# Causal masking of the attention probabilities by a select on GpSimd, with the query columns ordered token by position

**Profile.** One profiled execution on the slowest core, in us unless ns is written; L12 is line 12 of the kernel. 1 busy time (PEld: TensorE's weight loads), 2 busy tenths in 40 slices (PEclk: granted clock), 3 DMA queues, 4 the chain that ended last, 5 costly groups with the idle time before them and its releaser, 6 DMA issues. The chain is left out here.

```text
span 789.2 us, 13119 instructions
## 1 busy us (share of the span) xinstructions
PE 571.9 (72%) x4130; PEld 384.9 (49%) x4130; DVE 461.7 (58%) x1695; ACT 307.0 (39%) x529; POOL 265.9 (34%) x361
## 2 busy tenths in 40 slices
PE   6668237766077399998999899899625168999960
PEld 3337236766033145554545455444415168888860
DVE  5867753333653568886868688775226833344435
ACT  3131003333044057674656567556301034333322
POOL 2140406654455212221222124113024045566632
PEclk9799557898567579998989899999855579999995
DMA  5000701111237703333333332422227011111113
GB/s 170 0 1 0 281 14 41 42 43 46 66 56 168 119 17 72 91 100 98 81 90 86 95 100 71 100 74 72 61 101 259 0 32 41 42 42 45 42 47 140
DMA packets 89780, 60.05 MB, mean 76 GB/s; under 512 B 73585, under 2 KB 74610, under 8 KB 87826
## 3 DMA queue, kind: packets, MB, share of 16 engines
q1 hardware_dynamic: 85746, 51.09, 23.8%
q0 software_dynamic: 3968, 8.13, 3.7%
HBM read 38.49 MB, written 20.71 MB: 75 GB/s over the span
## 5 line engine op out<-in xcount | busy, mean ns | idle before, releaser
L1270 DVE CUSTOM_DVE_ANT_1 banks<-banks,a_mask 128x480 f32<-128x480 f32 (+14 forms) x480 | 191.0, 458 | 41.2 <-PE banks L1437 40.7
L1362 ACT ACTIVATE a_prob_<-banks 128x1024 f32<-128x1024 f32 (+1 forms) x192 | 163.0, 881 | 129.3 <-PE banks L1459 129.2
L1455 PE MATMUL banks<-a_q_u_,a_k_x_ 75*128 75x512 bf16 (+1 forms) x352 | 104.9, 377 | 22.2 <-DMA a_q_u_<-scratch_m_rows 22.0
L862 PE MATMUL banks<-f_hgt,f_w_now 128*112 128x128 f32 (+1 forms) x808 | 106.0, 285 | 14.8 <-ACT f_w_now L768 11.8
L1437 PE MATMUL banks<-a_k_u_,a_q_u_ 72*128 72x512 bf16 (+15 forms) x512 | 106.2, 310 | 3.8 <-DVE a_neg_max_ L1270 1.7
L862 PEld LDWEIGHTS banks<-f_hgt,f_w_now 128*112 128x112 f32 (+1 forms) x808 | 98.6, 189 | 18.4 <-ACT f_hgt L752 9.7
L1471 PE MATMUL banks<-a_prob_,a_v_g_ 128*32 128x512 f32 (+3 forms) x1024 | 95.5, 469 | 0.1
L1148 POOL TENSOR_SCALAR a_k_x_<-a_k_u_ 72x512 bf16<-72x512 bf16 x32 | 34.9, 1090 | 152.9 <-PE banks L1459 152.8
L1437 PEld LDWEIGHTS banks<-a_k_u_,a_q_u_ 72*128 72x128 bf16 x512 | 59.6, 149 | 53.3 <-DVE a_neg_max_ L1270 30.6
L535 POOL DMA_INDIRECT scratch_back_rows<-f_y,f_home x62 | 61.1, 986 | 65.6 <-DVE f_y L702 36.9
L529 POOL DMA_INDIRECT f_hg<-scratch_h_rows,f_source x62 | 60.2, 972 | 66.6 <-DVE f_home L665 48.0
(11 more groups left out here) (195 smaller groups left out, 687.1 us busy)
## 6 DMA issues: line engine op xcount, KB each, us to landing
a_q_u_<-scratch_q_parts SPq DMA_DIRECT2D x16, 576.0 KB
scratch_o_rows<-a_o_sb_ SPq DMA_DIRECT2D x32, 256.0 KB, 2.1
w<-in_w SPq DMA_DIRECT2D x2, 2048.0 KB, 10.1
w<-in_w SPq DMA_DIRECT2D x2, 1792.0 KB, 9.8
scratch_q_parts<-a_part_ SPq DMA_DIRECT2D x24, 128.0 KB
a_k_u_<-scratch_k_parts SPq DMA_DIRECT2D x48, 48.0 KB
scratch_h_rows<-f_h SPq DMA_DIRECT2D x8, 256.0 KB, 3.3
a_o_b_<-scratch_o_rows SPq DMA_DIRECT2D x8, 256.0 KB, 3.5
```

The lines of the kernel that those rows point to most:

```text
L862: last = nc.tensor.matmul(PS[0:FC, 4 + 2 * q + n, c * P:(c + 1) * P], w_now[q][:, n, c * FC:(c + 1) * FC], hgt[q][:], start=True, stop=True)
L1270: last = nc.vector.tensor_tensor_reduce(out=found, in0=found, in1=mask[:, :, TG - 4 * (t + 1):], scale=-1.0, scalar=-MASKED, op0=ALU.add, ...
L1362: nc.scalar.activation(prob[g % 2][kb][:, heads[0]:heads[-1] + 1].rearrange("p j c t -> p (j c t)").rearrange("p (n w) -> p n w", n=banks) ...
L1455: nc.tensor.matmul(PS[:, 3 + 2 * (e % 2) + n, 0:per * width], k_x[g % RING][0:ROWS + PARTS, kb * P:(kb + 1) * P], queries[:, j:j + per], s ...
```

**Old kernel.**

| what | value |
|---|---|
| time, median of 3 runs | 785.18 us (781.12 to 791.05) |
| profiled execution | 791.29 us, span 789.2 us |
| PE busy in the span | 571.9 us (72%) |
| VectorE busy | 461.7 us (58%) |
| ScalarE busy | 307.0 us (39%) |
| GpSimd busy | 265.9 us (34%) |
| mean granted TensorE clock | 0.829 |
| first and last score product of the groups (line 1455) | 275.6 and 557.3 us |

**Reference program.**

```python
q = qkv[..., :2 * Hx].reshape(Bx, 2 * NQ, Sx, HD)
k = jnp.repeat(k, 2 * NQ // NKV, axis=1)
v = jnp.repeat(v, NQ // NKV, axis=1)
scores = jnp.einsum('bhqd,bhkd->bhqk', q, k) / math.sqrt(HD)
causal = jnp.tril(jnp.ones((Sx, Sx), dtype=bool))
scores = jnp.where(causal, scores, -jnp.inf)
aw = jax.nn.softmax(scores, axis=-1)
aw = aw.reshape(Bx, NQ, 2, Sx, Sx)
aw = aw[:, :, 0] - lam * aw[:, :, 1]
attn = jnp.einsum('bhqk,bhkd->bhqd', aw, v) * (1.0 - LAMBDA_INIT)
```

**Modification.** The query columns of the scores, the probabilities and the outputs are ordered t outer, c inner, which is the order of positions, so the diagonal block of a head is a run of 128 columns. The score product reads the queries through a view with c inside (the buffer itself keeps c outside, so neighbouring columns lie 64 bf16 elements apart). The second product with identity and mask is left out. In its place GpSimd zeroes the late probabilities of each key block with a select on a [128, 4 x 128] view in place, four per group, between the exponential and the value product; the value product waits for it. GpSimd's order in a group becomes: split the maxima of group g+1, select for key block 0, copy out the keys of group g+2, selects for key blocks 1, 2, 3.

```diff
--- before.py
+++ after.py
@@ -956,7 +956,7 @@
         neg_max = [buf(f"neg_max{r}_", [P, TH]) for r in range(2)]
         max_rest = buf("max_rest", [P, TH])
         max_p = [buf(f"max_p{r}_", [P, PARTS, TH], BF16) for r in range(2)]
-        prob = [[buf(f"prob{r}_{kb}_", [P, JH, CQ, TH - 4 * kb]) for kb in range(NQ)] for r in range(2)]
+        prob = [[buf(f"prob{r}_{kb}_", [P, JH, TH - 4 * kb, CQ]) for kb in range(NQ)] for r in range(2)]
         o_sb = [buf(f"o_sb{r}_", [P, T]) for r in range(2)]
         o_b = [buf(f"o_b{r}_", [P, 2, T]) for r in range(2)]
         l_b = [buf(f"l_b{r}_", [P, KVH, TH]) for r in range(2)]
@@ -976,8 +976,8 @@
             "lam_sum", "lam_exp", "lam_mm", "coef_ready", "fills"))
         max_mm, max_done, max_step, mparts_ready, cut_done = (semaphore(n) for n in (
             "max_mm", "max_done", "max_step", "mparts_ready", "cut_done"))
-        score_mm, exp_done, pv_mm, o_copied, o_in = (semaphore(n) for n in (
-            "score_mm", "exp_done", "pv_mm", "o_copied", "o_in"))
+        score_mm, exp_done, masked, pv_mm, o_copied, o_in = (semaphore(n) for n in (
+            "score_mm", "exp_done", "masked", "pv_mm", "o_copied", "o_in"))
         v_in = [semaphore(f"v_in{r}_") for r in range(2)]
         max_out = [semaphore(f"max_out{r}_") for r in range(2)]
         max_in = [semaphore(f"max_in{r}_") for r in range(2)]
@@ -1163,6 +1163,13 @@
                 gp.wait_ge(max_step, 3 * g + 3)
                 nc.gpsimd.tensor_tensor(max_p[q][:, 2, :], max_rest[:], max_p[q][:, 1, :], ALU.subtract).then_inc(mparts_ready, 1)
 
+            def causal(g, kb):
+
+                gp.wait_ge(exp_done, NE * g + (2, 4, 5, 6)[kb])
+                block_p = prob[g % 2][kb][:, :, 0:4, :].rearrange("p j t c -> p j (t c)")
+                nc.gpsimd.affine_select(out=block_p, in_=block_p, pattern=[[0, JH], [1, P]], compare_op=ALU.is_ge, fill=0.0,
+                                        base=0, channel_multiplier=-1).then_inc(masked, 1)
+
             def weighted(b, n):
 
                 gp.wait_ge(r_in, 32 * (b + 1))
@@ -1170,9 +1177,7 @@
 
             def difference(b):
                 gp.wait_ge(n_mul, 2 * (b + 1))
-                nc.gpsimd.tensor_tensor(at[b][:].rearrange("p (t c) -> p c t", c=CQ),
-                                        o_b[b % 2][:, 0, :].rearrange("p (c t) -> p c t", t=TH),
-                                        o_b[b % 2][:, 1, :].rearrange("p (c t) -> p c t", t=TH), ALU.add).then_inc(at_ready, 1)
+                nc.gpsimd.tensor_tensor(at[b][:], o_b[b % 2][:, 0, :], o_b[b % 2][:, 1, :], ALU.add).then_inc(at_ready, 1)
 
             for r in range(RING):
                 nc.gpsimd.memset(k_x[r][64:96, :], 1.0).then_inc(fills, 1)
@@ -1196,10 +1201,13 @@
             cut_out(1)
             split_maxima(0)
             for g in range(GROUPS):
+                if g + 1 < GROUPS:
+                    split_maxima(g + 1)
+                causal(g, 0)
                 if g + 2 < GROUPS:
                     cut_out(g + 2)
-                if g + 1 < GROUPS:
-                    split_maxima(g + 1)
+                for kb in range(1, NQ):
+                    causal(g, kb)
                 if g >= KVH:
                     b, n = g // KVH - 1, g % KVH - NORM_AT - 3
                     if 0 <= n < 2:
@@ -1360,7 +1368,7 @@
                     ac.wait_ge(pv_mm, NQ * (g - 1))
                 b0 = 3 + 2 * (e % 2)
                 nc.scalar.activation(
-                    prob[g % 2][kb][:, heads[0]:heads[-1] + 1].rearrange("p j c t -> p (j c t)").rearrange("p (n w) -> p n w", n=banks),
+                    prob[g % 2][kb][:, heads[0]:heads[-1] + 1].rearrange("p j t c -> p (j t c)").rearrange("p (n w) -> p n w", n=banks),
                     PS[:, b0:b0 + banks, 0:per * width], ACT.Exp, scale=HD ** -0.5).then_inc(exp_done, 1)
 
             def copy_outputs(g):
@@ -1449,27 +1457,23 @@
                     pe.wait_ge(cut_done, g + 1)
                 if NE * g + e >= 2:
                     pe.wait_ge(exp_done, NE * g + e - 1)
-                queries = q_u[g // 2 % RING][:].rearrange("r g c j t -> r g j c t")[:, g % 2, :, :, 4 * kb:]
+                queries = q_u[g // 2 % RING][:].rearrange("r g c j t -> r g j t c")[:, g % 2, :, 4 * kb:, :]
                 for n in range(len(heads) // per):
                     j = heads[0] + n * per
-                    nc.tensor.matmul(PS[:, 3 + 2 * (e % 2) + n, 0:per * width], k_x[g % RING][0:ROWS + PARTS, kb * P:(kb + 1) * P],
-                                     queries[:, j:j + per], start=True, stop=False)
-                for n in range(len(heads) // per):
-                    found = PS[:, 3 + 2 * (e % 2) + n, 0:per * width].rearrange("p (j c t) -> p j c t", j=per, c=CQ)
-                    last = nc.tensor.matmul(found[:, :, :, 0:4], sb["ident_b"],
-                                            sb["mask"].rearrange("p (c t) -> p c t", c=CQ).unsqueeze(1).to_broadcast([P, per, CQ, 4]),
-                                            start=False, stop=True)
+                    last = nc.tensor.matmul(PS[:, 3 + 2 * (e % 2) + n, 0:per * width],
+                                            k_x[g % RING][0:ROWS + PARTS, kb * P:(kb + 1) * P],
+                                            queries[:, j:j + per], start=True, stop=True)
                 last.then_inc(score_mm, 1)
 
             def values(g, kb):
-                pe.wait_ge(exp_done, NE * g + (2, 4, 5, 6)[kb])
+                pe.wait_ge(masked, NQ * g + kb + 1)
                 if kb == 0:
                     pe.wait_ge(v_in[g % 2], 16 * loads(g))
                     if g >= 1:
                         pe.wait_ge(o_copied, g)
                 for j in range(JH):
-                    last = nc.tensor.matmul(PS[32 * j:32 * (j + 1), 7, :].rearrange("p (c t) -> p c t", t=TH)[:, :, 4 * kb:],
-                                            v_g[g % 2][:, kb, :], prob[g % 2][kb][:, j],
+                    last = nc.tensor.matmul(PS[32 * j:32 * (j + 1), 7, kb * P:],
+                                            v_g[g % 2][:, kb, :], prob[g % 2][kb][:, j].rearrange("p t c -> p (t c)"),
                                             start=(kb == 0), stop=(kb == NQ - 1), tile_position=(0, 32 * j))
                 last.then_inc(pv_mm, 1)
 
@@ -1637,12 +1641,11 @@
     row = np.stack([token, 2 * token, 2 * token + 1], axis=1)
     out["homes"] = np.stack([row // PIECE, row % PIECE], axis=1).astype(np.float32)
     out["spare"] = 2 * B * T + np.arange(most_tiles(2) * P, dtype=np.float32).reshape(-1, P).T
-    late = np.arange(P)[:, None, None] > np.arange(4)[None, None, :] * CQ + np.arange(CQ)[None, :, None]
     key = np.arange(4)[None, :] * CK + np.arange(CK)[:, None]
     amask = np.zeros((P, CK, TG))
     amask[:, :, TG - 4:] = (key[None] > (np.arange(P) // JH)[:, None, None]) * MASKED
     out["amask"] = amask.astype(np.float32)
-    out["squares"] = np.stack([above, np.ones((P, P)), np.eye(P), late.reshape(P, P) * MASKED], axis=1).astype(np.float32)
+    out["squares"] = np.stack([above, np.ones((P, P)), np.eye(P), np.zeros((P, P))], axis=1).astype(np.float32)
     out["router"] = np.stack([a["L0_ffn_w_router"], a["L1_ffn_gate_w"].T], axis=1)
     out["w1_0"] = a["L0_ffn_w1"].transpose(1, 0, 2)
     out["w2_0"] = a["L0_ffn_w2"].reshape(E, 4, F0 // 4, D).transpose(2, 0, 1, 3)
```

**Forecast.** TensorE was taken to set the pace; its 1.6 us saving per group was cancelled by 1.8 us of strided reads. Select waits added 13 to 25 us over 32 groups, plus a few us: likeliest 804 us, range 767 to 838.

**Outcome.** Change in run time: +34.1%.

The kernel takes 1053.15 us (median of 10 runs, 1050.55 to 1055.63) against 788.01 us before in the same comparison: ratio 1.341, 95% interval 1.336 to 1.346. It is 265 us slower.

A forecast was written before the change was run, and what follows sets the result against it.

The forecast's parts named there:

- the strided read at 46 ns more per 128 columns: Score product's query columns 128 bytes apart: if priced like a strided query load, 1.8 us more per group, cancelling the saving.
- named there only as full: Group loop: TensorE busy for all of a 20 us stretch at full clock; no change of clock was given a size.
- the mask products at 1.6 us per group: Group loop: eleven mask products and their loads go, about 1.6 us of TensorE per group, from 0.28 us per pair.
- the select stand in the path: Between exponential and value product: GpSimd selects of 1.1 us each delay value products, 0.4 to 0.8 us net per group.
- the forecast of a slower kernel: Whole kernel: likeliest 804 us, from 13 to 25 us over 32 groups plus a few us; slower by over 2%: 0.53.
- The case for a faster kernel, 762 us: Group loop: free strided columns and selects of 0.8 us or less save some 0.8 us per group; faster by over 2%: 0.22.
- Its own row, 17.29 of 20 us: Group loop before the change: VectorE busy 17.29 of a 20 us stretch, the limit that binds once TensorE is relieved.

**Why the prediction was wrong.**

The main cause of the 265 us is the strided read of the queries by TensorE, by its own pace and by the lower granted clock that came with it. In the new column order neighbouring columns of the score product lie 128 bytes apart, and 512 such columns take 0.85 us from start to start, where columns that lie together take 0.21 us at the high clock and 0.43 at the low one. With the mask products kept and no select, the new order alone took 1107.8 us (one run) against 789.0 before, and the granted clock of the loop fell from 0.94 to 0.50; the change, which has the select in place of the mask products, is 55 us below that. With the queries read in order and the rest of the change kept, the kernel took 879.9 us, 173 us less than the change.

Point by point:

- The prediction put the strided read at 46 ns more per 128 columns, 1.8 us per group, which just eats the saving. This is the step that failed: that the read costs time was right, the size was not. It was taken from a weight load with elements 32 bytes apart. Measured on the score product itself, at the full clock, it is (0.85 - 0.21) / 4 = 0.16 us per 128 columns, 3.5 times as much. Ten times 512 columns in a group make 6.4 us, by estimate 205 us over 32 groups if the clock had stayed high. A load of weights isn't a price for the moving side. The Trainium skill has the rule in "SBUF — State Buffer", section "Door 1: The DMA port swizzle": consecutive accesses to the same 16-byte line go at full bandwidth, two or more hits per line are needed for it, and each step to a new line pays. At 1.2 GHz the runs agree: with pairs of neighbours (4 bytes, then a jump of 128) 1024 columns took 1.07 us against 1.92 us for the columns read singly. At 2.4 GHz they do not: the pairs took 0.43 us per 512 columns, twice the 0.21 of columns that lie together, and runs of four were the shortest that went at full pace (0.23 us), so here the measurement decides.

- The clock was left out of the prediction's sum; it is named there only as full. In the loop of the change TensorE's record has no idle time and the granted clock was 0.50, against 0.94 before, so all else that it does took almost twice as long too: eight value products of 512 columns 1.94 us against 1.06. The steps of a group can be read one by one. Without the mask products it took 7.12 us at the full clock, against 8.0 with them. At the low clock it took 13.06 us, with a select or without, so the clock is 5.94 us of it. A group of the change took 17.33, and the 4.27 us between them are the strided read (ten times the step from 0.43 to 0.85 us). "TensorE: Matmul & The Clock Gate" of the Trainium skill says, in Part 1, that the throttled state is the default and activity releases it; its rule for practice, under "HAM oscillation", is to avoid gaps in which TensorE is idle. The kernel before agrees (0.50 in the first 7 us of the loop, 0.83 in the next 7, in which TensorE had no idle time). The change does not: 546 us without an idle gap in the record passed at 0.50.

- The prediction put the mask products at 1.6 us per group, and their removal as a saving of that at best. The price was too high: it took the 0.28 us that a pair of products lasts, while the next product starts 0.11 us after the pair does (410.84 after 410.73 us). Measured by leaving them out, they cost 0.88 us per group at the full clock (8.0 against 7.12). And the saving alone was a loss: with the mask products left out and nothing in their place the kernel took 817.1 us against 787.9, ratio 1.038 (1.023 to 1.052), and the clock in the loop fell from 0.94 to 0.77. Where the clock was low anyhow the saving was had: with the order changed, the kernel that kept the mask products was 55 us slower than the change.

- The prediction had the select stand in the path and hold the value products up by 0.4 to 0.8 us per group. It does not. It takes 0.64 us, not 1.1, and TensorE's products waited 0.4 us for it in the whole loop; at 17 us per group GpSimd has time to spare. The term was right only as a worry for a faster loop, which the change never reached. Since the forecast of a slower kernel was made of this term alone, its direction came out right by luck.

- The case for a faster kernel, 762 us, had a saving of 0.8 us per group before VectorE binds. Its own row, 17.29 of 20 us, leaves 1.1 to 1.2 us in a group of 8 to 9 us, so the 0.8 does not follow from it. Of its two premises the select of under 0.8 us held and the free strided columns did not.

What stays open is why the clock falls: the new order alone took it to 0.50, but by what is not shown. With the strided read gone, two kernels still took 880 and 886 us, 92 and 97 us above before, at clocks of 0.65 and 0.62 over the loop. Leaving out the mask products alone cost 29 us; the rest can't be charged to the select of the change, since each of the two has a slow part of its own (an exponential of 1.67 us, a select of 1.58 us) that makes TensorE wait when its clock is high. A kernel with a read in order, an exponential of 0.88 us and a select of 0.64 us was not tried. Nor is it shown why the kernel of before left the low clock some ten us into the loop, while the one without mask products stayed there for 24 us with TensorE never idle in its record; with the strided read the mask products didn't bring the high clock either.

**What to carry to other kernels.**

When a layout is turned so that one engine gets a long run, look at every other reader of the same order: here GpSimd got runs of 128, and TensorE's moving operand got runs of one, in 5120 columns per group. Price a strided operand by a product that reads it so, and check it at once by the distance from start to start of that product, at both clocks. Price work that goes by that distance too, not by how long one product lasts. And before taking work from TensorE in a loop that it paces, look at the granted clock of the loop: here 0.88 us less work per group was outweighed by a clock that fell with it.

**What the runs showed of the hardware that was not expected.**

- A bf16 moving operand with columns 128 bytes apart goes at 0.85 us per 512 columns at 1.2 GHz and at 2.4 GHz alike. Pairs of neighbours go at 0.43 us per 512 at both: full pace at 1.2 GHz (1024 columns in 1.07 us), half pace at 2.4 GHz. Runs of four go at 0.23 us at 2.4 GHz.
- The time of GpSimd's select on the same 512 elements differs with the innermost run of the pattern: 0.64 us with runs of 128, 1.58 us with runs of 4, 2.4 us with runs of 2 (in a pattern of one dimension more). In key block 3 of the column order of before, and in the version with pairs, the elements of a head lie together in memory all the same, so it is the pattern and not the memory that costs.
- ScalarE's exponential from PSUM to fp32 in SBUF goes from 0.88 to 1.67 us on average when the written elements lie 128 bytes apart.
- Less work on TensorE made the kernel slower: 817.1 us against 787.9, with the granted clock of the loop at 0.77 against 0.94. A group without the mask products took 7.12 us at the full clock and 13.06 at the low one.
